# The last two steps of fc2 merged into one accumulation group per tile

## The edit

Fc2's step 30 is no longer spread into fc1's step 31. After fc1's last step, each of the 16 tiles takes its 6 matmuls of step 30 and later its 6 of step 31 into the same PSUM bank, and is added to `z` once. The step-30 part of a tile is issued four tiles ahead of the step-31 part. The bank wait (`zev`) stands ahead of the step-30 part, and `zd` is raised after the step-31 part. At the end, VectorE's `g_mul` follows one tile behind `z_add` instead of two.

```diff
-                    if g >= 1:
+                    if 1 <= g < NST - 1:
                         for k in z_after(r):
                             z_add(g - 1, k)
...
             for k in range(16):
-                z_add(NST - 1, k)
-                if k >= 2:
-                    g_mul(k - 2)
-            g_mul(14)
+                z_add(NST - 2, k)
+                if k >= 1:
+                    g_mul(k - 1)
             g_mul(15)
...
-                scalar.wait_ge(zev, 16 * (NST - 1) + e + 1)
+                scalar.wait_ge(zev, 16 * (NST - 2) + e + 1)
...
-            def z_mm(s, k):
+            def z_mm(s, k, at=None):
+
                 nt, blk = z_tile(k)
-                zi = 16 * s + k
+                zi = 16 * (s if at is None else at) + k
+                first = at is None or at == s
+                last = at is None or at != s
...
-                if zi >= 5:
+                if zi >= 5 and first:
                     tensor.wait_ge(zev, zi - 4)
                 for i in range(2):
...
-                               start=(i == 0), stop=(i == 1))
-                inst.then_inc(zd, 1)
+                               start=(first and i == 0), stop=(last and i == 1))
+                if last:
+                    inst.then_inc(zd, 1)
...
-                    if g >= 1:
+                    if 1 <= g < NST - 1:
                         for k in z_after(r):
                             z_mm(g - 1, k)
-            for k in range(16):
-                z_mm(NST - 1, k)
+
+            for k in range(20):
+                if k < 16:
+                    z_mm(NST - 2, k, NST - 2)
+                if k >= 4:
+                    z_mm(NST - 1, k - 4, NST - 2)
```

## What the kernel has to compute

```python
w1 = _dequant(fc1_q, fc1_scales, G)          # 1024 x 4096
y = silu(hf @ w1 + fc1_bias)
w2 = _dequant(fc2_q, fc2_scales, G)          # 4096 x 1024
z = y @ w2 + fc2_bias
...
g = silu(xn + 0.5 * z)
return x + s * g
```

## Where the time went without the edit

| what | value |
|---|---|
| time, median of 3 runs | 2253.33 us (2253.11 to 2255.08) |
| profiled execution, its own time | 2260.34 us |
| span in the trace, slowest core (core 6) | 2258.8 us |
| spans of the other cores | 2247.3 to 2254.5 us |
| PE busy, share of the span | 95% |
| DVE / ACT / POOL busy | 47% / 23% / 29% |
| mean granted TensorE clock, core 6 | 0.985 |

### Profiler output for the unedited kernel

How to read it: one execution, slowest core, us unless ns; L and a number is a source line. 1 busy time by engine, 2 the same in 40 slices (tenths; PEclk the granted TensorE clock), 3 DMA queues, 4 the chain that set the end, 5 groups by cost and what they waited for, 6 DMA issues and landing times.

```text
span 2258.8 us, 33125 instructions; the slowest of 8 cores (2247.3 to 2258.8 us)
## 1 busy us (share of the span) xinstructions
PE 2153.2 (95%) x11532; PEld 1154.4 (51%) x11729; DVE 1066.2 (47%) x1696; ACT 525.2 (23%) x762; POOL 649.1 (29%) x426
## 2 busy tenths in 40 slices
PE   3889999999999989999999999999999999999997
PEld 2656676577677554444444444444444444444443
DVE  6554533533533544704545464644444444444437
ACT  2233332432423421221111112121111211111112
POOL 1033543633734743312121212121112222211113
PEclk9879999999999999999999999999999999999998
DMA  6137865965975896534242424324332433322153
GB/s 190 38 94 213 237 160 135 243 170 141 244 212 154 211 265 178 160 116 131 70 168 84 163 90 135 108 86 153 131 112 99 145 117 139 118 96 92 52 173 121
DMA packets 99842, 324.33 MB, mean 144 GB/s; under 512 B 9520, under 2 KB 16992, under 8 KB 98656
## 3 DMA queue, kind: packets, MB, share of 16 engines
q1 hardware_dynamic: 95072, 313.81, 46.7%
q10 hardware_dynamic: 4608, 8.39, 1.0%
HBM read 236.15 MB, written 86.01 MB: 143 GB/s over the span
## 4 chain that ended last, share of the span: by engine, by line
PE 85%; DMA 5%; DVE 3%; issue 2%; ACT 2%; POOL 1%; DVEq 1%; SPq 0%; POOLq 0%; ACTq 0%
PE PS L1303 26%; PE PS L1304 26%; PE PS L1302 25%; PE PS L1402 2%; DMA w_sc<-RH 2%; PE PS L1409 2%; PE PS L1364 1%; PE PS L1386 1%; DMA RW<-xt 1%; PE PS L1456 1%; POOL RH L675 1%; DMA RW<-wv 1%; PE PS L1372 1%; DMA RW<-wq 1%; DVE RX L799 0%
## 5 line engine op out<-in xcount | busy, mean ns | idle before, releaser
L1302 PE MATMUL PS<-RW,RX 128*128 128x512 bf16 (+1 forms) x1523 | 524.8, 345 | 3.3 <-ACT RH L1141 1.8
L1303 PE MATMUL PS<-RW,RX 128*128 128x512 bf16 (+1 forms) x1518 | 522.7, 344 | 0.7
L1304 PE MATMUL PS<-RW,RX 128*128 128x512 bf16 (+1 forms) x1516 | 521.8, 344 | 0.9
L714 POOL TENSOR_TENSOR RW<-RW 128x512 bf16<-128x512 f32 x128 | 157.8, 1234 | 896.2 <-ACT RW L1274 896.2
L1009 DVE TENSOR_TENSOR RX<-PS,RX 128x512 f32<-128x512 f32 x360 | 247.4, 690 | 352.5 <-PE PS L1304 351.0
L1304 PE MATMUL PS<-RH,RW 128*128 128x512 bf16 x877 | 332.4, 379 | 1.1
L1303 PE MATMUL PS<-RH,RW 128*128 128x512 bf16 x876 | 332.0, 379 | 1.3
L1302 PE MATMUL PS<-RH,RW 128*128 128x512 bf16 x871 | 330.1, 379 | 2.0 <-ACT RH L1169 1.0
L1268 ACT ACTIVATE RW<-RW,b1s 128x512 f32<-128x512 f32 x128 | 92.4, 722 | 957.7 <-DVE RW L1029 957.7
L1303 PE MATMUL PS<-RX,RW 128*128 128x512 bf16 x762 | 293.4, 385 | 4.8 <-issue 2.9
L1302 PE MATMUL PS<-RX,RW 128*128 128x512 bf16 x715 | 275.5, 385 | 11.7 <-DVE RX L799 5.1
(11 more groups left out here) (121 smaller groups left out, 2109.0 us busy)
## 6 DMA issues: line engine op xcount, KB each, us to landing
RW<-w_sc SPq DMA_DIRECT2D x32, 1792.0 KB, 11.1
RX<-w_sc SPq DMA_DIRECT2D x32, 1024.0 KB, 6.4
RW<-fq SPq DMA_DIRECT2D x47, 512.0 KB, 10.6
RW<-fs SPq DMA_DIRECT2D x47, 512.0 KB, 13.0
w_sc<-RH SPq DMA_DIRECT2D x20, 896.0 KB, 5.9
w_sc<-RW SPq DMA_DIRECT2D x12, 896.0 KB, 6.6
w_sc<-RH SPq DMA_DIRECT2D x20, 512.0 KB, 6.2
RH<-fq SPq DMA_DIRECT2D x17, 512.0 KB, 6.9
```

The source lines that it names most:

```text
L714: gpsimd.tensor_tensor(WB[:, y + 512:y + 1024], rw(YT_O + 512 * q, 512), WB[:, y:y + 512], ALU.subtract).then_inc(yop, 1)
L1302: tensor.matmul(out, lh, rh_, start=start, stop=False)
L1303: tensor.matmul(out, lh, rl, start=False, stop=False)
L1304: return tensor.matmul(out, ll, rh_, start=False, stop=stop)
```

## Forecast, written ahead of the run

TensorE was taken to bound the end up to its last matmul, VectorE behind it. The last add starts 8.2 us later, less 2.1 us missing behind it: 6.1 us slower, 2259.4 us, range 2256.0 to 2262.5.

## Measured

The kernel needs nearly the same time, 0.27% more.

Over nine runs of each on the chip the changed kernel took 2261.81 us in the median and the kernel before 2254.91 us; the ratio is 1.0027, with a 95% interval of 1.0018 to 1.0037. That is 6.1 us slower (0.0027 x 2254.91), between 4.1 and 8.3. In some runs, three of the nine of the changed kernel and two of the nine of the kernel before among them, the cores of one or both dies were at a lower granted clock; the medians hold all runs, while every ratio leaves such runs out and every mean over cores leaves such dies out.

A forecast was written before the change was run, and what follows sets the result against it.

The forecast's parts named there:

- The hole: TensorE before tiles 5 to 15: waiting for the bank takes 1.40 us instead of 0.215, a 1.18 us hole; eleven make 13.0.
- The last tile's add: VectorE at the end: it starts about 3.7 us after the last matmul, at 2258.2 instead of 2249.99.
- From the last add to the end: VectorE's end: tile 13's multiply and add, 2.14 us, move ahead of the last add and are missing behind it.
- The way out: VectorE's last multiplies, freed of GpSimd's additions, fall from 1.43 to 0.64 us, giving back 3 us: 2256.5, within 0.2%, chance 0.24.

## Afterwards

### Why the prediction was right

The main cause of the measured 6.1 us is a hole in TensorE's stream ahead of each of tiles 5 to 15. With five PSUM banks and the step-30 part of a tile issued four tiles ahead of its step-31 part, each new tile needs the bank whose last matmul TensorE has just issued. It then waits for the tile's add: 1.39 us from issue to issue in place of 0.216, eleven times, 12.9 us. This is shown from both ends: with a sixth bank, in the same order, the kernel took 0.9966 of the time before (0.9953 to 0.998) where the change took 1.0027, and with three tiles ahead instead of four the waits vanish from the trace as well and the mean span over cores is 5.9 us below that of the kernel before. The Trainium skill has the guard behind this wait ("PSUM — Partial Sum Buffer", PSUM bank collisions raise a hardware error): order by semaphore, bank by bank, any two engines that use one. No run here leaves the guard out. What it costs where nothing lies between two uses of a bank is shown: an add and two hand-overs, 0.56 + 0.69 + 0.14 us.

Point by point:

- The hole was forecast as 1.18 us, from an add's start 0.56 us after a tile's last issue, its 0.69 us and TensorE's return 0.15 us after an add; eleven of them as 13.0 us. Measured: 1.17 us, eleven, 12.9 us.
- The last tile's add was forecast 3.7 us behind the last matmul instead of 7.9, because VectorE would have no backlog until the last four tiles. Measured: 3.26 us. The forecast shows no working for the 3.7: rounds of 1.96 us (add and multiply) from tile 11 on, with tile 13's multiply and add ahead of the last add, make 4.0 rather than 3.7. The adds of tiles 11 to 14 started at 2244.92, 2246.22, 2248.09 and 2250.06, so the first round took 1.30 us and not 1.96, which is most of the distance from 4.0 to 3.26.
- From the last add to the end, 8.8 us less 2.1 was forecast, since tile 13's multiply and add now come ahead of it. Measured: 2259.6 - 2252.81 = 6.8 us.
- The forecast was 6.1 us slower, 2259.4 us. Measured were 0.27%, 6.1 us, and a median of 2261.81. Of the 2.4 us to 2259.4, 1.6 are that the kernel before, timed again in the same series, stood at 2254.91 and not at 2253.33; the other 0.8 are that the medians differ by 6.9 us and the ratio gives 6.1. The mechanism was right and each term came out within half a microsecond; that the sum agrees to a tenth is luck, since the trace's own terms make 5.6 and the interval reaches from 4.1 to 8.3.
- The way out was that the multiplies of the last rounds would fall from 1.43 to 0.64 us each, once GpSimd's additions no longer run beside them, and give back 3 us. (0.64 was half of a record of two multiplies that overlap; one by itself takes 0.68.) They did fall, to 0.68 us, up to the tile ahead of the last rounds: GpSimd's addition is over there before the next multiply starts (at 2225.03 against 2226.71 in one round). In the rounds that set the end three took 1.35 to 1.44 us, one 0.68 and the last 1.66, so the 3 us did not come.

The fc1 step that runs without products in between had no part in it: with that alone the kernel took 1.000 of the time before (0.9989 to 1.0012). The gain is real, and the holes took more than it gave: without them, with six banks, the merged kernel ends 9.97 us behind its last matmul instead of 16.7. VectorE has one add and one multiply per merged tile, 1.30 us, where TensorE has 12 matmuls, 2.59 us, so they no longer queue up until the last four tiles. All merged kernels also had the multiply one tile behind the add; what that gave by itself is not shown.

### What to carry to other kernels

Where a loop issues work ahead through a ring of banks, count how much lies between the last use of a bank and its next first use: with a ring of five and four ahead it is nothing, and every turn pays the full path to the engine that empties the bank and back. One bank more turned 0.27% slower into 0.34% faster here, and one place less ahead took the waits away too. A saving on the engine that ends last is worth looking for even where the first version with it is slower: take the stage apart into what was gained (here 6.7 us) and what was newly waited for (12.9 us).

### What the runs showed of the hardware

VectorE's multiply of two operands in SBUF (128 x 512, float32) takes 0.68 us alone and 1.34 to 1.45 us beside a GpSimd addition (L738), 1.65 to 1.66 for the last multiply of the merged kernels, while its add with one operand in PSUM takes 0.68 to 0.69 us in both. At the end of the five kernels, over all eight cores and leaving out 32 multiplies that are recorded in pairs, each of the 312 without an addition beside it took 0.68 us and none of the 296 with one took less than 1.34. In the changed kernel, around 2247 us:

```profile
2246.35 1.27 POOL L738 TENSOR_TENSOR RW<-RW 128x512 f32<-128x512 f32 x1 [2.50 <-DVE RW L1045]
...
2246.82 1.35 DVE L1045 TENSOR_TENSOR RW<-RW,RH 128x512 f32<-128x512 f32 x1
...
2248.09 0.68 DVE L1009 TENSOR_TENSOR RW<-PS,RW 128x512 f32<-128x512 f32 x1
...
2248.31 1.27 POOL L738 TENSOR_TENSOR RW<-RW,RH 128x512 f32<-128x512 f32 x1 [0.69 <-DVE RW L1045]
```

GpSimd's addition ends at 2247.62 and the multiply 0.55 us later, at 2248.17; the add of 2248.09 overlaps the next addition by 0.46 us and is no longer for it. The Trainium skill says so too ("SBUF — State Buffer", Who interferes with whom): a VectorE instruction with two SBUF inputs contends with a GpSimd instruction that reads SBUF, one with at most one SBUF input outside the two-port modes does not. The trace agrees on both, by the numbers above. A round of add and multiply, from start to start, is 1.96 us where each multiply lies beside an addition, and 1.30 where none does.

TensorE's granted clock stayed at 1.00, the level of 2.4 GHz, through the stretch in which TensorE idled 11.15 of 42 us in eleven pieces. It fell only behind the last matmul of 2249.55: from 2254.5 us on it is 0.50, 1.2 GHz, and the 0.80 of the last stretch is a mean of both levels.
